# Cross attention with layer norm on one core: in odd steps the maximum's passes go to five visits instead of four, and VectorE's list is written anew

## The chip, the cores and the metric

The kernel runs on one core of a Trainium2 chip. The metric is the device time of one execution in microseconds; the number of record is the median of several runs. A span is the time from the first to the last recorded instruction of the one execution that the profiler took.

## What is computed

For each of 16 batches: 256 queries of width 256 attend to 77 keys with 16 heads of width 16, then an output projection, a residual and a layer norm.

```python
Q = (query @ Wq.T + bq).reshape(B, Sq, N_HEADS, D_K).transpose(0, 2, 1, 3)
K = (key_value @ Wk.T + bk).reshape(B, Skv, N_HEADS, D_K).transpose(0, 2, 1, 3)
V = (key_value @ Wv.T + bv).reshape(B, Skv, N_HEADS, D_K).transpose(0, 2, 1, 3)
scores = jnp.einsum('bhqd,bhkd->bhqk', Q, K) / np.sqrt(D_K)
attn = jax.nn.softmax(scores, axis=-1)
context = jnp.einsum('bhqk,bhkd->bhqd', attn, V).transpose(0, 2, 1, 3).reshape(B, Sq, D_MODEL)
x = context @ W_o.T + b_o + query
mu = jnp.mean(x, axis=-1, keepdims=True)
var = jnp.mean(jnp.square(x - mu), axis=-1, keepdims=True)
return (x - mu) / jnp.sqrt(var + LN_EPS) * ln_gamma + ln_beta
```

B is 16, Sq 256, Skv 77, D_MODEL 256, N_HEADS 16, D_K 16. All inputs and outputs are float32.

## The kernel before

The work is a software pipeline of steps s, written out as straight code for each engine. In step s the kernel makes the scores, the exponentials and part of the weighting of batch s, finishes weighting, normalizes and projects batch s-1, takes the residual and layer norm of batch s-2, stores batch s-3, and finds the row maxima of batch s+1. Queries are projected for two batches at once, in the even steps up to 12 (`project_q`). The odd steps up to 11 split the next x into two parts instead (`split_x`).

Precision is kept by splitting a float32 value into a high and a low part (`_h`, `_l`, or `hi`, `lo`), so one product is two or three matmuls. The keys of one half of the heads (f, of two) stand side by side in one packed row of 616 columns, five tiles of 128 rows (t). A pair of tiles is a unit, and a step has five units u, called visits of the scores here.

TensorE's list for a step is a loop over visits u and places (`part`) 0 to 3 in it. At places 0 and 1 it makes the two score tiles of the visit (`score_tile`, into `ps_s`). At places 2 and 3 of visit 1 it weights values with units 3 and 4 of the step before (`weigh`, into `ps_acc`); of visit 3 it weights units 0 and 1; of visit 4 unit 2. At (3, 1) it turns the context of the batch before (`turn_context`, into `ps_x`), and behind visit 4 it does the output projection (`project_out`). `next_q` in visits 0 and 1 of even steps projects queries. From step 4 on most score tiles are two matmuls instead of three (`merged`).

The maximum's passes j = 0 to 7 (`max_scores`, a matmul of 308 columns into one of two `ps_d` banks) are put among these by the table `tasks`, which says which pass follows which place. Pass j waits until VectorE has reduced maximum j-2, because it writes the same bank. The ninth task, DMAX, is the transposition of the eight maxima (`turn_maxima`); ScalarE writes its result beside the queries (`write_maxima`, ahead of exponential 4), and the next step's scores wait for that (`m_done`).

VectorE's list for a step is a row of calls: `denominators(f)` and `normalize(f)` for the two halves of the heads, eight times `max_of(j)`, `residual`, two `statistics`, `aggregate`, `context_lo_part` (the low part of the turned context, which `project_out` waits for), two `centre`, and `split_x`. Each engine works strictly through its own list and waits on semaphores. GpSimd makes the low part of each exponential (`p_l`, which `weigh` waits for) and parts of the layer norm.

Of the kernel before, what the change touches and what calls it, by code (L numbers as in the profile page):

```python
# [47 lines left out]
B, SQ, D, SKV, H = 16, 256, 256, 77, 16  # L48
# [5 lines left out]
QT = SQ // P  # L54
# [6 lines left out]
DMAX = QT * HALVES * 2  # L61
# [73 lines left out]
def cross_attention_kernel(nc, xT, x, cT, wqT, wkT, wvT, woT, bias_cols, bias_rows, ident,  # L135
                           minus_low, minus_high, out):
    ctx = ExitStack()
    with ctx:
# [3 lines left out]
        def sem(name):  # L142
            return ctx.enter_context(nc.semaphore(name))
# [95 lines left out]
        x_hi, x_lo = sem("x_hi"), sem("x_lo")  # L239
# [5 lines left out]
        pe_o, y_done = sem("pe_o"), sem("y_done")  # L245
        stats_done, var_done = sem("stats_done"), sem("var_done")
# [159 lines left out]
        def _(pe):  # L406
# [68 lines left out]
            def step(S, between={}):  # L475

                s = S.first
# [31 lines left out]
                def score_tile(u, n):  # L509

                    f, t = divmod(2 * u + n, TILES)
                    if n == 0:
                        S.wait(pe, exp16, UNITS, u - 1)
                        if s == 0 and u == 1:
                            pe.wait_ge(bo_done, 1)
                    if u == 0 and n == 0:
                        S.wait(pe, m_done, 1, 1)
                        S.wait(pe, q_lo_done, 1, 2 - s % 2)
                        if s == 0:
                            pe.wait_ge(minus_copied, 2 * (KSLOTS - 1) * 16)  # L520
                        elif s % 2 == 0 and s >= 4:
                            S.wait(pe, ld_twin[s // 2 % 2], 32, -32 * (s % 4), by=4)
                            S.wait(pe, ld_mix[s // 2 % 2], 16 * 4, -16 * 4 * (s % 4), by=4)
                    tile = slice(t * P, (t + 1) * P)
                    cols = slice(s % 2 * SQ, (s % 2 + 1) * SQ)
                    slot = s // 2 % 2
                    q = (q_low if t < LOW_TILES else q_high)[slot][:, f, cols]
                    o = ps_s[(UNITS * s + u) % 2][:, n, :]
                    mm(o, kblk[:, s % KSLOTS, f, 0, tile], q, True, False)
                    if s >= 4 and merged(t):  # L530

                        ins = mm(o, kblk[:, s % KSLOTS, f, 1, tile], q_mix[slot][:, f, t >= LOW_TILES, cols], False, True)
                    else:
                        mm(o, kblk[:, s % KSLOTS, f, 0, tile], q_lo[slot][:, f, cols], False, False)
                        ins = mm(o, kblk[:, s % KSLOTS, f, 1, tile], q, False, True)
                    if n == 1:
                        ins.then_inc(pe_s, 1)
# [66 lines left out]
                def next_q(f):  # L604
# [5 lines left out]
                    else:  # L610
# [5 lines left out]
                tasks = {(0, 0): 0, (0, 1): 1, (1, 0): 2, (1, 1): 3, (2, 0): 4, (2, 1): 5, (3, 0): 6, (3, 1): 7,  # L616
                         (4, 1): DMAX}
                if S.project_q and s > 0:
                    tasks = {(0, 0): 0, (0, 1): 1, (0, 2): 2, (1, 0): 3, (1, 2): 4, (2, 0): 5, (2, 2): 6, (3, 1): 7,
                             (4, 1): DMAX}  # L620
                for u in range(UNITS):
                    for part in range(4):
                        if part < 2 and S.scores:
                            score_tile(u, part)
                        if part >= 2 and u == 1 and S.output:
                            weigh(part + 1, 0, 1)
                            weigh(part + 1, 1, 1)
                        if part >= 2 and u == 3 and S.scores:
                            weigh(part - 2, 0, 0)
                            weigh(part - 2, 1, 0)  # L630
                        if part >= 2 and u == 4 and S.scores:
                            weigh(2, part - 2, 0)
                        if (u, part) == (3, 1) and S.output and s < B:
                            turn_context(0, 1)
                        if (u, part) in tasks and S.maxima:
                            j = tasks[u, part]
                            max_scores(j) if j < DMAX else turn_maxima()
                        if part == 1 and u < 2 and S.project_q:
                            next_q(u)
                    if u == 4 and S.output and s < B:  # L640
                        project_out(0, 1)
                    if u in between:
                        between[u]()
# [192 lines left out]
        def _(dve):  # L836
# [50 lines left out]
            def split_x():  # L887
                lo(xT_l[:], xT_raw[:], xT_h[:]).then_inc(x_lo, 1)
# [29 lines left out]
            def step(S, between={}):  # L918

                s = S.first  # L920
# [8 lines left out]
                def max_of(j):  # L929

                    n, t, f = j // 4, j // 2 % 2, j % 2
                    S.wait(dve, pe_d, DMAX, DMAX + j + 1)
                    if j == 0:
                        S.wait(dve, pe_m, 1, 1)
                    h0 = f * HH + n * DMAX_HEADS
                    v_.tensor_reduce(maxima[:, t, h0:h0 + DMAX_HEADS],  # L936
                                     ps_d[((DMAX + 1) * (s + 1) + j) % 2][:, 0:DMAX_HEADS * SKV]
                                     .rearrange("p (h k) -> p h k", k=SKV), AX.X, ALU.max).then_inc(max_done, 1)
                    if j in between:
                        between[j]()  # L940

                def denominators(f):


                    S.wait(dve, pe_e, UNITS, 0 if f else UNITS // 2 + 1 - UNITS)
                    v_.reciprocal(recip[:, f], accumulated(f)[:, :, :, DK]).then_inc(rec_done, 1)

                def normalize(f):

                    S.wait(dve, rec_done, HALVES, f + 1 - HALVES)  # L950
                    if f == 0:
                        S.wait(dve, pe_t, 1, -1)
                    v_.tensor_tensor(ctx_n[:, :, f * P:(f + 1) * P].rearrange("p t (h w) -> p t h w", w=DK),  # L953
                                     accumulated(f)[:, :, :, 0:DK],
                                     recip[:, f].unsqueeze(3).broadcast_to([P, QT, HH, DK]),
                                     ALU.mult).then_inc(norm_done, 1)

                def residual():

                    if s == 2:  # L960
                        dve.wait_ge(v_low, V_TASKS)
                    S.wait(dve, pe_o, 1, -1)
                    S.wait(dve, ld_x[s % 2], 8, -8 * (s % 2))
                    if not last:
                        S.wait(dve, centred, QT, -2 * QT)
                    v_.tensor_tensor(y_s.rearrange("p t d -> p (t d)"), ps_x[1][:],
                                     x_rows[:, s % 2].rearrange("p t d -> p (t d)"), ALU.add).then_inc(y_done, 1)

                def statistics(t):
                    v_.bn_stats(stats[:, t], y_s[:, t]).then_inc(stats_done, 1)  # L970

                def aggregate():

                    S.wait(dve, eps_added, 1, -2)
                    for t in range(QT):
                        v_.bn_aggr(meanvar[:, t], stats[:, t]).then_inc(var_done, 1)

                def centre(t):

                    o = s % 2  # L980
                    if t == 0:
                        if s == 2:
                            dve.wait_ge(ld_v[1], 16 * NSEG)
                        S.wait(dve, var_done, QT, -QT)
                        S.wait(dve, st_out[o], 8, -16 - 8 * o)
                    v_.scalar_tensor_tensor(result[:, o, t], y_s[:, t], meanvar[:, t, 0:1], gamma_sb,  # L986
                                            ALU.subtract, ALU.mult).then_inc(centred, 1)

                def context_lo_part(*halves):
                    f, n = halves[0], len(halves)  # L990
                    S.wait(dve, ctx_hi, 1, f if s == B else 0)
                    S.wait(dve, pe_o, 1, -1)
                    bank, at = context_turned(s, f)
                    lo(ctx_l[:, f:f + n], bank[:, at:at + n * SQ].rearrange("p (f q) -> p f q", q=SQ),
                       ctx_h[:, f:f + n]).then_inc(ctx_lo, 1)
# [5 lines left out]
                def when(on, *what):  # L1001
                    if on:
                        for fn, *args in what:
                            fn(*args)

                if last:
# [15 lines left out]
                        v_.scalar_tensor_tensor(r, r, rs_y[:, (B - 1) % 2, t:t + 1], beta_sb, ALU.mult, ALU.add).then_inc(finished, 1)  # L1022
                    return

                when(S.output, (denominators, 0))
                when(S.maxima, (max_of, 0))
                when(S.output, (normalize, 0))
# [155 lines left out]
```

## Time and profile before

| | before |
|---|---|
| median of 3 runs | 224.54 us (224.3 to 224.83) |
| profiled execution, its own time | 219.7 us |
| its span | 217.7 us |
| TensorE matmul busy | 199.0 us, 91% |
| VectorE busy | 177.3 us, 81% |
| ScalarE busy | 171.6 us, 79% |
| GpSimd busy | 158.2 us, 73% |

The profiled execution is one run and is shorter than the median of the others; durations are read from it. PE is TensorE's matmuls, PEld its weight loads, DVE VectorE, ACT ScalarE, POOL GpSimd. Records of one engine overlap, so the distance between two starts says more than a duration. All matmuls of the helpers share line 408; they are told apart by what they write.

### The profile page before, as it was taken

Reading aid. Unit: us, or ns where it says so; the run is one execution under the profiler, and the core shown is the slowest. Engines: PE = TensorE matmul, PEld = TensorE weight load, DVE = VectorE, ACT = ScalarE, POOL = GpSimd, SP = SyncE. Lnnn points to the kernel's source line nnn. Section 1 sums busy time; section 2 is a strip of 40 time slices with the busy share of each in tenths; the row PEclk is TensorE's granted clock in tenths of the full one; section 3 lists DMA queues with packets and bytes.
Section 4 is the critical chain, followed back from the end, with each engine's and each line's share of the span. In section 5 each row is a group of like instructions: output and inputs, shape, how many; then the busy total and the mean of one; then the engine's idle time right before and its main releaser. Section 6 shows DMA issues by size and latency. Waiting matters only on the chain.

```text
span 217.7 us, 6809 instructions
## 1 busy us (share of the span) xinstructions
PE 199.0 (91%) x2676; PEld 183.6 (84%) x2676; DVE 177.3 (81%) x385; ACT 171.6 (79%) x313; POOL 158.2 (73%) x148
## 2 busy tenths in 40 slices
PE   0999999899999999999999999999999999999840
PEld 0997898889899989998999899989998999898730
DVE  5699999555796897889788978897889788883794
ACT  4599569879768988897889888988898887888330
POOL 9999454694546866795679667966896679779943
PEclk9999999999999999999999999999999999999996
DMA  6947322413757954794469537954694179211022
GB/s 191 337 98 204 77 53 57 163 50 122 248 106 195 240 174 94 191 226 144 99 157 241 167 85 181 225 159 88 178 229 91 58 180 225 88 53 51 11 89 96
DMA packets 32968, 31.14 MB, mean 143 GB/s; under 512 B 11291, under 2 KB 27042, under 8 KB 32937
## 3 DMA queue, kind: packets, MB, share of 16 engines
q1 hardware_dynamic: 31704, 29.45, 52.6%
q10 hardware_dynamic: 1232, 1.26, 1.9%
q8 instruction: 21, 0.34, 0.7%
q14 instruction: 11, 0.08, 0.1%
HBM read 11.32 MB, written 4.19 MB: 71 GB/s over the span
## 4 chain that ended last, share of the span: by engine, by line
PE 64%; POOL 13%; issue 9%; DVE 7%; ACT 3%; DMA 2%; POOLq 0%; DVEq 0%; ACTq 0%
PE ps_x L408 20%; PE ps_s L408 17%; PE ps_acc L408 15%; PE ps_d L408 8%; POOL p_l L1127 8%; POOL result L1135 3%; PE ps_x L578 2%; DMA w_raw<-in_wkT 2%; POOL rs_y L1148 2%; DVE maxima L936 2%; PE ps_d L506 1%; DVE vrest L880 1%; DVE xT_l L841 1%; DVE c_l L841 1%; DVE ctx_n L953 1%
## 5 line engine op out<-in xcount | busy, mean ns | idle before, releaser
L1127 POOL TENSOR_TENSOR p_l<-p,p_h 128x512 f16<-128x512 f32 x80 | 95.4, 1199 | 44.9 <-ACT p_h L761 44.6
L936 DVE TENSOR_REDUCE maxima<-ps_d 128x4 f32<-128x308 f32 x128 | 57.2, 465 | 13.5 <-PE ps_d L408 12.2
L760 ACT ACTIVATE p<-ps_s 128x512 f32<-128x512 f32 x80 | 47.5, 594 | 16.7 <-PE ps_s L408 15.7
L761 ACT ACTIVATE p_h<-ps_s 128x512 f16<-128x512 f32 x80 | 47.4, 592 | 0.0
L408 PE MATMUL ps_acc<-vblk,p_h 128*128 128x34 bf16 (+1 forms) x960 | 47.0, 182 | 0.3 <-POOL p_l L1127 0.3
L408 PEld LDWEIGHTS ps_acc<-vblk,p_h 128*128 128x128 f16 x960 | 42.7, 96 | 4.5 <-issue 1.6
L408 PE MATMUL ps_acc<-vblk,p_l 128*128 128x34 bf16 (+1 forms) x640 | 45.0, 181 | 0.0
L408 PE MATMUL ps_s<-q_low,kblk 128*128 128x256 f32 x144 | 37.9, 283 | 1.1 <-issue 1.0
L408 PEld LDWEIGHTS ps_acc<-vblk,p_l 128*128 128x128 f16 x640 | 38.7, 96 | 0.0
L408 PEld LDWEIGHTS ps_s<-q_low,kblk 128*128 128x128 f32 x144 | 27.2, 189 | 2.1 <-issue 1.3
L986 DVE SCALAR_TENSOR_TENSOR result<-y,meanvar,rows_sb 128x256 f32<-128x256 f32 x30 | 28.7, 996 | 0.0
L408 PE MATMUL ps_s<-q_mix,kblk 128*128 128x256 f32 x96 | 26.4, 281 | 0.0
L408 PE MATMUL ps_s<-q_high,kblk 128*128 128x256 f32 x80 | 23.2, 313 | 0.0
L408 PE MATMUL ps_d<-kblk,q_high 128*128 128x308 f32 x64 | 22.4, 352 | 0.3 <-DVE maxima L936 0.2
L1135 POOL TENSOR_TENSOR result<-result,rows_sb 128x512 f32<-128x512 f32 x15 | 19.4, 1296 | 2.6 <-ACT result L802 2.6
L408 PE MATMUL ps_d<-kblk,q_low 128*128 128x308 f32 x64 | 20.8, 330 | 0.6
L841 DVE TENSOR_TENSOR ctx_l<-ps_x,ctx_h 128x512 fp32r<-128x512 f32 (+1 forms) x16 | 10.8, 674 | 9.1 <-ACT ctx_h L768 9.1
L408 PEld LDWEIGHTS ps_s<-q_mix,kblk 128*128 128x128 f32 x96 | 18.2, 189 | 0.0
L408 PE MATMUL ps_x<-wo_l,ctx_h 128*128 128x256 f32 x64 | 18.0, 282 | 0.0
L408 PE MATMUL ps_x<-wo_h,ctx_l 128*128 128x256 f32 x64 | 18.0, 282 | 0.0
L408 PE MATMUL ps_x<-wo_h,ctx_h 128*128 128x256 f32 x64 | 18.0, 282 | 0.0
L408 PE MATMUL ps_s<-q_lo,kblk 128*128 128x256 f32 x64 | 18.0, 281 | 0.0
(102 smaller groups left out, 498.1 us busy)
## 6 DMA issues: line engine op xcount, KB each, us to landing
xT_raw<-in_xT SPq DMA_DIRECT2D x8, 512.0 KB, 4.3
x_rows<-in_x SPq DMA_DIRECT2D x16, 256.0 KB, 3.8
out_dram<-result SPq DMA_DIRECT2D x15, 256.0 KB, 2.4
q_mix<-q_lo SPq DMA_DIRECT2D x12, 256.0 KB, 5.0
kblk<-kT SPq DMA_DIRECT2D x64, 38.5 KB, 2.2
kblk<-kblk SPq DMA_DIRECT2D x6, 256.0 KB, 3.3
q_mix<-q_low SPq DMA_DIRECT2D x6, 256.0 KB, 4.4
q_mix<-q_high SPq DMA_DIRECT2D x6, 256.0 KB, 5.9
```

The lines of the kernel that those rows point to most:

```text
L408: return nc.tensor.matmul(o, w, m, start=start, stop=stop, skip_group_check=True)
L506: ins = nc.tensor.transpose(max_bank(DMAX)[0:MROWS, t * P:(t + 1) * P], maxima[:, t, :], ident_sb[:])
L578: ins = nc.tensor.transpose(bank[:, at + qt * P:at + (qt + 1) * P], ctx_n[:, qt, f * P:(f + 1) * P], ident_sb[:])
L760: nc.scalar.activation(p32[:, n % P32SLOTS], ps_s[n % 2][:], ACT.Exp, scale=SCALE)
L761: nc.scalar.activation(p_h[:, n % PSLOTS], ps_s[n % 2][:], ACT.Exp, scale=SCALE).then_inc(exp16, 1)
L841: return v_.tensor_tensor(out_, whole, hi.bitcast(F32), ALU.subtract)
L880: v_.tensor_tensor(vrest[:, v % 2].rearrange("p b (f h w) -> p (b f) h w", h=HH, w=DK), ps_acc[v % 2][0:SKV, :].rearrange("p (c h w) -> p ...
L936: v_.tensor_reduce(maxima[:, t, h0:h0 + DMAX_HEADS], ps_d[((DMAX + 1) * (s + 1) + j) % 2][:, 0:DMAX_HEADS * SKV] .rearrange("p (h k) -> p ...
L986: v_.scalar_tensor_tensor(result[:, o, t], y_s[:, t], meanvar[:, t, 0:1], gamma_sb, ALU.subtract, ALU.mult).then_inc(centred, 1)
L1127: g_.tensor_tensor(p_l[:, n % PSLOTS], p32[:, n % P32SLOTS], p_h[:, n % PSLOTS], ALU.subtract).then_inc(rest16, 1)
L1135: g_.tensor_tensor(r, r, beta_sb.unsqueeze(1).broadcast_to([P, QT, D]), ALU.add).then_inc(result_done, 1)
L1148: g_.tensor_tensor(rs_y[:, slot], rs_v[:, slot], minus_half[:], ALU.pow).then_inc(root_done, 1)
```

## The change

The odd steps below 15, and step 14, get a table of their own. In it passes 2, 3 and 4, 5 and 6, and 7 follow the score tiles of visits 1, 2, 3 and 4, and the transposition stands at (4, 3), behind the weighting with unit 2 and right ahead of the output projection. In the even steps 2 to 12 pass 4 moves from (1, 2) to (1, 1). VectorE gets a list of its own for the odd steps 3 to 13; steps 1 and 14 keep the old list.

```diff
                 if S.project_q and s > 0:
-                    tasks = {(0, 0): 0, (0, 1): 1, (0, 2): 2, (1, 0): 3, (1, 2): 4, (2, 0): 5, (2, 2): 6, (3, 1): 7,
+                    tasks = {(0, 0): 0, (0, 1): 1, (0, 2): 2, (1, 0): 3, (1, 1): 4, (2, 0): 5, (2, 2): 6, (3, 1): 7,
                              (4, 1): DMAX}
+                elif 0 < s < B - 1:
+                    tasks = {(0, 0): 0, (0, 1): 1, (1, 0): 2, (2, 0): 3, (2, 1): 4, (3, 0): 5, (3, 1): 6, (4, 0): 7,
+                             (4, 3): DMAX}
...
+                if s % 2 == 1 and 2 < s < B - 1:
+                    denominators(0)
+                    max_of(0)
+                    normalize(0)
+                    max_of(1)
+                    residual()
+                    max_of(2)
+                    S.wait(dve, y_done, 1, -1)
+                    statistics(0)
+                    statistics(1)
+                    denominators(1)
+                    normalize(1)
+                    max_of(3)
+                    S.wait(dve, stats_done, QT, -QT)
+                    max_of(4)
+                    aggregate()
+                    max_of(5)
+                    max_of(6)
+                    context_lo_part(0, 1)
+                    max_of(7)
+                    centre(0)
+                    centre(1)
+                    if S.split_x:
+                        S.wait(dve, x_hi, 1, 5, by=2)
+                        split_x()
+                    return
```

Two places show what moves. The first is VectorE's list in step 7, from the residual to the centring. `maxima` is a maximum, `recip` the denominators, `ctx_n` the normalized context, `ctx_l` its low part once turned. Before:

```order
L966 TENSOR_TENSOR y<-ps_x,x_rows 128x512
L936 TENSOR_REDUCE maxima<-ps_d 128x4 x2
L970 BN_STATS stats<-y 128x6 x2
L946 RECIPROCAL recip<-ps_acc 128x16
L936 TENSOR_REDUCE maxima<-ps_d 128x4
L976 BN_AGGR meanvar<-stats 128x2 x2
L953 TENSOR_TENSOR ctx_n<-ps_acc,recip 128x2x128
L936 TENSOR_REDUCE maxima<-ps_d 128x4 x3
L841 TENSOR_TENSOR ctx_l<-ps_x,ctx_h 128x512
L986 SCALAR_TENSOR_TENSOR result<-y,meanvar,rows_sb 128x256 x2
```

The same stretch of VectorE's list in the changed kernel, whose line numbers are three higher:

```order
L969 TENSOR_TENSOR y<-ps_x,x_rows 128x512
L939 TENSOR_REDUCE maxima<-ps_d 128x4
L973 BN_STATS stats<-y 128x6 x2
L949 RECIPROCAL recip<-ps_acc 128x16
L956 TENSOR_TENSOR ctx_n<-ps_acc,recip 128x2x128
L939 TENSOR_REDUCE maxima<-ps_d 128x4 x2
L979 BN_AGGR meanvar<-stats 128x2 x2
L939 TENSOR_REDUCE maxima<-ps_d 128x4 x2
L844 TENSOR_TENSOR ctx_l<-ps_x,ctx_h 128x512
L939 TENSOR_REDUCE maxima<-ps_d 128x4
L989 SCALAR_TENSOR_TENSOR result<-y,meanvar,rows_sb 128x256 x2
```

Maximum 3 stands behind the statistics, the denominators and the second normalize now, and maximum 7 behind `ctx_l`.

The second place is the end of TensorE's list in step 7, from the last score matmul to the first of the output projection (`ps_x<-bo_parts`). Before:

```order
L408 MATMUL ps_s<-q_mix,kblk 128x256
L506 MATMUL ps_d<-ident_sb,maxima 32x128 x2
L408 MATMUL ps_acc<-vblk,p_h 128x34 x3
L408 MATMUL ps_acc<-vblk,p_l 128x34 x2
L408 MATMUL ps_acc<-vblk,p_h 128x34 x3
L408 MATMUL ps_acc<-vblk,p_l 128x34 x2
L408 MATMUL ps_acc<-vblk,p_h 128x34 x3
L408 MATMUL ps_acc<-vblk,p_l 128x34 x2
L408 MATMUL ps_acc<-vblk,p_h 128x34 x3
L408 MATMUL ps_acc<-vblk,p_l 128x34 x2
L408 MATMUL ps_x<-bo_parts,pick 128x256
```

The same end of TensorE's list in the changed kernel:

```order
L408 MATMUL ps_s<-q_mix,kblk 128x256
L408 MATMUL ps_acc<-vblk,p_h 128x34 x3
L408 MATMUL ps_acc<-vblk,p_l 128x34 x2
L408 MATMUL ps_acc<-vblk,p_h 128x34 x3
L408 MATMUL ps_acc<-vblk,p_l 128x34 x2
L408 MATMUL ps_acc<-vblk,p_h 128x34 x3
L408 MATMUL ps_acc<-vblk,p_l 128x34 x2
L408 MATMUL ps_acc<-vblk,p_h 128x34 x3
L408 MATMUL ps_acc<-vblk,p_l 128x34 x2
L506 MATMUL ps_d<-ident_sb,maxima 32x128 x2
L408 MATMUL ps_x<-bo_parts,pick 128x256
```

The transposition (L506) has moved behind the weighting with unit 2.

## Rows read from the trace of the kernel before

**Rows 1.** Busy time by stretch, step 7: length, engines, clock, DMA.
```profile
core 0: us, PE busy (x) PEld busy (x) DVE busy (x) ACT busy (x) POOL busy (x), PEclk, DMA share, GB/s
110.93:120.56 9.63, 9.53 (x152) 8.92 (x151) 8.29 (x20) 8.60 (x17) 8.04 (x8) 1.00 0.94 222
```

**Rows 2.** TensorE's timeline in step 7: start, us, instruction.
```profile
110.93 0.28 PE L408 MATMUL ps_s<-q_low,kblk 128*128 128x256 f32 x1
...
111.17 0.31 PE L408 MATMUL ps_d<-kblk,q_low 128*128 128x308 f32 x1
111.31 0.28 PE L408 MATMUL ps_s<-q_low,kblk 128*128 128x256 f32 x1
...
112.76 0.41 PE L408 MATMUL ps_d<-kblk,q_low 128*128 128x308 f32 x1
113.01 0.26 PE L408 MATMUL ps_acc<-vblk,p_h 128*128 128x51 bf16 x3
...
114.06 0.36 PE L408 MATMUL ps_s<-q_high,kblk 128*128 128x256 f32 x1
...
114.38 0.30 PE L408 MATMUL ps_d<-kblk,q_high 128*128 128x308 f32 x1
...
115.32 0.41 PE L408 MATMUL ps_d<-kblk,q_high 128*128 128x308 f32 x1
...
115.93 0.60 PE L578 MATMUL ps_x<-ident_sb,ctx_n 128*128 128x128 f32 x4
...
116.51 0.24 PE L408 MATMUL ps_acc<-vblk,p_h 128*128 128x34 bf16 x3
...
118.09 0.38 PE L506 MATMUL ps_d<-ident_sb,maxima 128*32 128x128 f32 x2
...
118.82 0.36 PE L408 MATMUL ps_x<-bo_parts,pick 128*128 128x256 f32 x1
...
120.56 0.28 PE L408 MATMUL ps_s<-q_low,kblk 128*128 128x256 f32 x1
```

**Rows 3.** The list of waits: engine waiting, for whom, total us, times, longest.
```profile
PEld ps_d L408 <- DVE maxima L936: 4.9, 21, 0.4
```

**Rows 4.** VectorE's timeline in step 7, with the idle time ahead in brackets.
```profile
111.52 0.48 DVE L936 TENSOR_REDUCE maxima<-ps_d 128x4 f32<-128x308 f32 x1 [0.75 <-PE ps_d L408]
...
112.24 0.47 DVE L936 TENSOR_REDUCE maxima<-ps_d 128x4 f32<-128x308 f32 x1
112.62 0.68 DVE L966 TENSOR_TENSOR y<-ps_x,x_rows 128x512 f32<-128x512 f32 x1
113.22 0.86 DVE L936 TENSOR_REDUCE maxima<-ps_d 128x4 f32<-128x308 f32 x2
113.99 0.74 DVE L970 BATCH_NORM_STATS2 stats<-y 128x6 f32<-128x256 f32 x2
114.65 0.24 DVE L946 RECIPROCAL recip<-ps_acc 128x16 f32<-128x16 f32 x1
114.81 0.46 DVE L936 TENSOR_REDUCE maxima<-ps_d 128x4 f32<-128x308 f32 x1
...
115.33 0.39 DVE L953 TENSOR_TENSOR ctx_n<-ps_acc,recip 128x256 f32<-128x256 f32 x1
...
117.73 0.69 DVE L841 TENSOR_TENSOR ctx_l<-ps_x,ctx_h 128x512 fp32r<-128x512 f32 x1 [0.55 <-ACT ctx_h L768]
118.34 1.78 DVE L986 SCALAR_TENSOR_TENSOR result<-y,meanvar,rows_sb 128x256 f32<-128x256 f32 x2
```

**Rows 5.** VectorE's timeline from step 14 into step 15.
```profile
193.76 1.40 DVE L986 SCALAR_TENSOR_TENSOR result<-y,meanvar,rows_sb 128x256 f32<-128x256 f32 x1
195.08 0.24 DVE L946 RECIPROCAL recip<-ps_acc 128x16 f32<-128x16 f32 x1
195.36 0.43 DVE L953 TENSOR_TENSOR ctx_n<-ps_acc,recip 128x256 f32<-128x256 f32 x1
```

**Rows 6.** GpSimd's timeline at the end of step 14.
```profile
193.49 1.39 POOL L1127 TENSOR_TENSOR p_l<-p,p_h 128x512 f16<-128x512 f32 x1
195.93 1.17 POOL L1127 TENSOR_TENSOR p_l<-p,p_h 128x512 f16<-128x512 f32 x1 [1.05 <-ACT p_h L761]
```

## The prediction

> **What bounds the kernel now.** I read the stretches first. In the odd step shown, from 110.93 to 120.56, TensorE is busy for 9.53 of 9.63 us, at a granted clock of 1.00 (the 2.4 GHz level) [rows 1]; no other engine passes 8.92. So TensorE sets the length of a step. Its "busy" hides waits, though. The timeline of its matmuls shows them as distances between starts [rows 2]. All times below are counted from the step's start (110.93 is 0). Two score matmuls take 0.24 (110.93 to 111.17), so 0.12 each, and an unhindered pass of the maximum takes 0.14 (111.17 to 111.31). Pass 3 starts at 1.83 and the next instruction at 2.08 (113.01): a pass that had to wait costs 0.25, since its weights are loaded only then. Pass 6 starts at 4.39 and so ends at 4.64. The list of waits puts 4.9 us in 21 waits of weight loads for ps_d on VectorE's maxima [rows 3]. The places are a queue of two: pass j needs the bank that maximum j-2 has emptied.
>
> VectorE's own timeline [rows 4] gives its prices, as distances between starts: maximum 0.39, normalize 0.33 (it stands between the maxima of 111.52 and 112.24, 0.72 less 0.39), residual 0.60, two statistics 0.66, denominators 0.16. A maximum starts 0.35 after its pass's start (111.17, 111.52). A pass that waits is released 0.51 after the start of the maximum that it waits for (114.81, 115.32). Where normalize stands right behind its denominators, it starts 0.28 behind them, not 0.16 (195.08, 195.36) [rows 5].
>
> **The odd steps 5 to 13, walked through.** The new table moves passes 3 to 7 one place down each: 3, 4 into visit 2, 5, 6 into visit 3, 7 into visit 4. The transposition goes behind weigh(2).
>
> TensorE, in the new order: passes 0 to 2 stay, pass 2 still ends near 1.36. Two score matmuls to 1.60, and weigh(3), weigh(4) follow at once; they take 1.05 (113.01 to 114.06), to 2.65 instead of 3.13. So far 0.48 is gained: pass 3 with its wait is gone from here. Then score tile 0.32 (114.06 to the next pass, with 0.08 for the change from short to long weight loads), pass 3, tile 0.24, pass 4, tile 0.24: TensorE reaches pass 5 at 3.73.
>
> VectorE: maximum 0, normalize, maximum 1 and residual are as before, so maximum 2 starts at 2.29 (113.22). Now follow the statistics at 2.68, denominators at 3.34, normalize at 3.62, and only at 3.95 maximum 3. Pass 5 needs just that one: it is released at 3.95 + 0.51 = 4.46, and TensorE stands 0.73. Pass 5 ends at 4.71, where pass 6 ended at 4.64 before. **The 0.48 is given back, and 0.07 more.** The spread removes the wait for the fourth maximum and makes one of the same end, because normalize(1), 0.33 and its 0.12, was moved ahead of maximum 3. That normalize was not awaited so early: the turning of the context at 5.00 before [rows 2] now comes at 5.07.
>
> From there the rest runs as before with 0.05 to 0.07 on it, until visit 4. Pass 7 adds 0.14 there. weigh(2) then takes its 0.51, and TensorE would be at the transposition at 7.9. This one waits for maximum 7, which VectorE now does behind context_lo. context_lo started at 6.80 (117.73), held by ScalarE's ctx_h [rows 4]; now 6.86. It takes 0.61 (117.73, 118.34) [rows 4], maximum 7 starts at 7.47 and releases the transposition at 7.98. That is another 0.1. Transposition 0.2 to 0.3, then the output projection, 1.74 (118.82 to 120.56), perhaps less 0.08, since its first weight load is no longer behind short ones. The step ends at 9.86 to 9.96 instead of 9.63: **+0.23 to +0.33, I take +0.27, five times (steps 5, 7, 9, 11, 13), +1.35.** The next step's scores wait for the maxima's write by ScalarE, two activations behind the transposition; they end some 0.1 ahead of the projection's end, so I put nothing there.
>
> **Step 3** is longer by unmerged score matmuls, 0.12 for each of eight tiles, which cover most of the wait at pass 5: +0.1.
>
> **Step 14** has the new table but VectorE's old list, since the new one holds for odd steps above 2. There maximum 3 waits for pass 3, which comes at 2.97: start 3.32, then statistics 3.71, denominators 4.37, maximum 4 4.53, aggregate, normalize(1) at 5.07 (0.52 behind maximum 4's start, as at 114.81 to 115.33, with the row of normalize at 0.4 long). The context is turned at 5.5 instead of 5.0, and TensorE's weigh(0) follows at 6.2 instead of 5.58. Pass 7 comes at 7.5, maximum 7 starts at 7.86, and context_lo is now behind it: 8.25, done 0.69 later, so the projection starts at 9.0 instead of 7.89. The step ends 1.1 later. The transposition itself is at 8.4 instead of 7.16, and exponential 4 follows ScalarE's maxima, which GpSimd's last p_l of the step waits for (1.05 idle for p_h at 195.93) [rows 6]. The p_l of step 15 stand behind that one in GpSimd's order, so the tail takes the larger number. **+1.2.**
>
> **Step 1** has the old list too, without statistics and residual. Normalize(1) is late by some 0.25, pass 7 adds 0.14, and context_lo behind maximum 7 holds the projection: pass 7's start + 0.35 + 0.39 + 0.69 + 0.05 = 1.48, against 1.24 of TensorE's own way there (0.14, 0.36, 0.54, 0.2). **+0.65.**
>
> **Even steps 2 to 12.** Pass 4 leaves the middle of weigh(3), weigh(4), where it cost some 0.22 (0.14, and 0.08 for the change of weight loads as at 114.06), and stands ahead of the second query projection. Maximum 2 releases it there just about when TensorE comes (pass 2, + 0.35 + 0.51 = 0.86, against 0.14 + 0.36 + 0.14 + 0.24 = 0.88, and its weights want to load 0.12 earlier), so it costs 0.14 to 0.25. VectorE's list is as it was, and weigh(4)'s end still releases its denominators. Six steps, -0.15 in all; bounds -0.6 and +0.2.
>
> **Sum.** 1.35 + 0.1 + 1.2 + 0.65 - 0.15 = +3.15. The profiled execution took 219.7 (a span of 217.7 and 2.0 around it), and would take 222.85. The median of the runs is 224.54; the same 3.15 on it gives 227.7.
>
> **A cost that I put at nothing.** Behind maximum 7 VectorE centres twice and splits x, which the query projection of the next step needs. They start 0.44 later. In the trace the second centre takes 1.40, the p_l beside it 1.39 where p_l alone takes 1.17 [rows 5, 6]: one of the pair pays for that p_l. When the pair starts later, the first should pay and the second be free, since the next p_l waits for exponential 4; the pair would end where it did. The Trainium skill, SBUF — State Buffer, section "SBUF: two separate sides", calls the pair of ports that VectorE and GpSimd share an exclusive lock, held for the whole instruction by whoever starts first. By that rule the lateness is absorbed, as in my sum; if both paid in part instead, the projection would wait, which is the third case below.
>
> **The cases.**
> - Forecast, chance 0.77: 226.3 to 229.3.
> - *Faster*, 0.06. VectorE is ready for pass 5 when TensorE comes: maximum 3 would have to start by 3.1, 0.85 earlier than its list allows by the rows. Pass 5 at 3.73 then costs 0.14 and the odd step ends by VectorE's and ScalarE's way at some 9.15, -0.48 in five steps, -2.4; with +1.85 of steps 1 and 14 and nothing in step 3 that is -0.55 to -0.7: 223.9. For it speaks that 0.48 is really free until 3.13; against it, that every instruction of VectorE ahead of maximum 3 has its length in the rows.
> - *The lock's cost shows*, 0.08: x's split ends 0.44 later, and four or five query projections wait 0.3 each: +1.3, 229.0.
> - *Steps 1 and 14 cost little*, because something behind them waits longer than my rows show: +1.3 alone, 225.8; chance 0.05. For step 1 TensorE's starts leave no idle time behind it; for step 14 GpSimd's tail speaks against it.
> - *No change*, 0.04: the waits move and nothing is added, which asks for a 0.25 gain in the even steps too (their better bound), and the case before: 224.6.
>
> The range reaches from the case of two cheap steps to a dear step 14 with the lock's cost: 225.5 to 229.7. A difference under 0.2%, 0.45 us, can't be told from none in this kernel. Slower than that in the first, third and fourth case, 0.90; faster 0.06; same 0.04.
>
> **What will show it.** In the odd steps from 5 on, weigh(3) starts near 1.6; TensorE's third pass costs 0.14 without a wait; the wait sits at pass 5, 0.6 to 0.8 long, released by maximum 3; VectorE's normalize(1) stands ahead of maximum 3 and nobody waits for it. The transposition starts near 8.0 and the step is 9.9 long. Step 14 lasts 10.7, with the context turned at 5.5 and the projection held by ctx_l; step 1 0.65 longer. The clock stays at 1.00. The forecast is wrong if pass 5 doesn't wait, if the two centres cost twice a p_l, or if steps 1 and 14 keep their lengths.

## The result and the profile after

The changed kernel is slower: median 225.76 us (222.81 to 228.18, 8 runs) beside 224.51 us (219.56 to 225.16, 8 runs) of the kernel before, ratio 1.0143, 95% interval 1.0088 to 1.0197. Some executions of either kernel take about 5 us longer than the rest, in unlike parts of the two sets, so both ranges are wide and the medians differ by only 1.25, while the ratio is taken from the shorter ones. The two profiled executions took 222.8 and 219.7 us; their spans are 220.8 and 217.7, so +3.1; the granted clock is 1.00 in all the stretches compared below.

The first view is the busy time by stretch: steps 1, 3, 7, 8 and 14 of the changed kernel. Behind the start and end stands the length, then each engine's busy us and instructions, the granted clock, the DMA share and GB/s.

```profile
43.91:54.68 10.77, 10.49 (x159) 9.76 (x159) 6.12 (x14) 8.33 (x16) 7.26 (x7) 1.00 0.32 95
67.26:77.42 10.16, 10.04 (x160) 9.66 (x159) 8.42 (x20) 8.20 (x16) 7.84 (x8) 1.00 0.85 207
111.59:121.52 9.93, 9.34 (x153) 8.86 (x151) 8.30 (x20) 8.18 (x16) 7.83 (x8) 1.00 0.91 215
121.52:133.67 12.15, 12.15 (x164) 11.08 (x163) 10.38 (x24) 11.00 (x21) 8.08 (x8) 1.00 0.43 116
187.67:198.55 10.88, 9.78 (x152) 8.79 (x151) 7.61 (x21) 8.43 (x17) 7.84 (x8) 1.00 0.16 51
```

The same view of the kernel before for steps 1 and 14 (step 7 is in [rows 1]):

```profile
43.94:54.09 10.15, 10.15 (x158) 9.85 (x159) 6.46 (x14) 8.60 (x16) 7.22 (x7) 1.00 0.29 87
...
185.97:195.58 9.61, 9.50 (x152) 8.89 (x151) 8.24 (x21) 7.80 (x16) 8.05 (x8) 1.00 0.18 58
```

TensorE does the same work in step 7 and is busy 0.19 us less in a step that is 0.30 us longer: what was added is waiting. The same reading for every step, from the first score matmul of one step to that of the next, gives this balance (the lengths are rounded from three decimals and can differ by 0.01 from those of a view):

| steps | before | after | difference | predicted |
|---|---|---|---|---|
| 1 | 10.15 | 10.77 | +0.62 | +0.65 |
| 3 | 10.11 | 10.17 | +0.06 | +0.1 |
| 5 | 9.86 | 9.92 | +0.06 | +0.27 |
| 7, 9, 11, 13 | 9.63 to 9.66 | 9.92 | +1.12 in all | +1.08 |
| 2 to 12, even, together | 73.35 | 73.21 | -0.14 | -0.15 |
| 14 | 9.61 | 10.88 | +1.27 | +1.1 |

They sum to +3.0; the rest of the 3.1 lies behind step 14, in the tail (22.10 before, 22.24 after).

TensorE's timeline in step 7, start, us, instruction and in brackets the idle time ahead. It answers to [rows 2].

```profile
111.59 0.28 PE L408 MATMUL ps_s<-q_low,kblk 128*128 128x256 f32 x1
...
113.19 0.25 PE L408 MATMUL ps_acc<-vblk,p_h 128*128 128x51 bf16 x3
...
114.24 0.37 PE L408 MATMUL ps_s<-q_high,kblk 128*128 128x256 f32 x1
...
115.20 0.28 PE L408 MATMUL ps_s<-q_mix,kblk 128*128 128x256 f32 x1
116.07 0.41 PE L408 MATMUL ps_d<-kblk,q_high 128*128 128x308 f32 x1 [0.59 <-DVE maxima L939]
...
116.67 0.60 PE L578 MATMUL ps_x<-ident_sb,ctx_n 128*128 128x128 f32 x4
...
119.61 0.39 PE L506 MATMUL ps_d<-ident_sb,maxima 128*32 128x128 f32 x2
119.76 0.36 PE L408 MATMUL ps_x<-bo_parts,pick 128*128 128x256 f32 x1
...
121.52 0.36 PE L408 MATMUL ps_s<-q_low,kblk 128*128 128x256 f32 x1
```

Weighing starts at 1.60 of the step (113.19), 0.48 earlier than before. The pass at 116.07, 4.48 of the step, is the first with an idle time in brackets. It starts 0.87 behind the score matmul ahead of it (115.20), where 0.12 is usual, so the wait is 0.75; the brackets show less, since they count from that matmul's recorded end. VectorE's timeline in the same step, against [rows 4], says why:

```profile
114.27 0.74 DVE L973 BATCH_NORM_STATS2 stats<-y 128x6 f32<-128x256 f32 x2
114.93 0.24 DVE L949 RECIPROCAL recip<-ps_acc 128x16 f32<-128x16 f32 x1
115.21 0.42 DVE L956 TENSOR_TENSOR ctx_n<-ps_acc,recip 128x256 f32<-128x256 f32 x1
115.55 0.85 DVE L939 TENSOR_REDUCE maxima<-ps_d 128x4 f32<-128x308 f32 x2
...
118.48 0.69 DVE L844 TENSOR_TENSOR ctx_l<-ps_x,ctx_h 128x512 fp32r<-128x512 f32 x1 [0.55 <-ACT ctx_h L771]
119.09 0.47 DVE L939 TENSOR_REDUCE maxima<-ps_d 128x4 f32<-128x308 f32 x1
119.47 1.26 DVE L989 SCALAR_TENSOR_TENSOR result<-y,meanvar,rows_sb 128x256 f32<-128x256 f32 x2
```

Maximum 3 starts at 115.55, 0.34 behind the second normalize, and the pass that needs its bank follows 0.52 later. Maximum 7 (119.09) stands behind `ctx_l` and lets the transposition go at 119.61, 0.52 later again. The list of waits, engine waiting, for whom, total us, times, longest, holds fewer and longer waits than [rows 3]:

```profile
PEld ps_d L408 <- DVE maxima L939: 6.1, 14, 0.8
...
PE ps_d L408 <- DVE maxima L939: 3.2, 6, 0.6
```

### The profile page after: what moved, and what is told of

It is laid out like the page before. It is cut to its first block, busy times and chain, and to the rows that moved or that the text cites. A ratio compares the mean times of both kernels' runs of the same rounds, so it can differ in the third digit from the quotient of the medians.

```text
span 220.8 us, 6803 instructions
## 1 busy us (share of the span) xinstructions
PE 198.2 (90%) x2676; PEld 183.0 (83%) x2676; DVE 174.7 (79%) x385; ACT 172.4 (78%) x313; POOL 156.4 (71%) x148
## 3 DMA queue, kind: packets, MB, share of 16 engines
q10 hardware_dynamic: 1232, 1.26, 1.9%
## 4 chain that ended last, share of the span: by engine, by line
PE 51%; POOL 15%; DVE 14%; issue 11%; ACT 5%; DMA 2%; POOLq 0%; DVEq 0%; ACTq 0%
PE ps_x L408 19%; PE ps_s L408 11%; PE ps_acc L408 11%; POOL p_l L1156 9%; PE ps_d L408 6%; DVE maxima L939 4%; POOL result L1164 3%; PE ps_x L578 2%; DMA w_raw<-in_wkT 2%; POOL rs_y L1177 2%; DVE stats L973 1%; DVE y L969 1%; DVE ctx_n L956 1%; PE ps_d L506 1%; DVE vrest L883 1%
## 5 line engine op out<-in xcount | busy, mean ns | idle before, releaser
L1156 POOL TENSOR_TENSOR p_l<-p,p_h 128x512 f16<-128x512 f32 x80 | 93.7, 1176 | 49.8 <-ACT p_h L764 48.7
L939 DVE TENSOR_REDUCE maxima<-ps_d 128x4 f32<-128x308 f32 x128 | 58.3, 467 | 20.4 <-PE ps_d L408 18.6
L408 PE MATMUL ps_acc<-vblk,p_h 128*128 128x34 bf16 (+1 forms) x960 | 46.5, 182 | 0.5 <-POOL p_l L1156 0.3
L408 PEld LDWEIGHTS ps_acc<-vblk,p_h 128*128 128x128 f16 x960 | 42.0, 96 | 4.5 <-issue 1.6
L408 PE MATMUL ps_s<-q_low,kblk 128*128 128x256 f32 x144 | 38.5, 287 | 1.1 <-issue 1.0
L989 DVE SCALAR_TENSOR_TENSOR result<-y,meanvar,rows_sb 128x256 f32<-128x256 f32 x30 | 24.6, 860 | 0.0
L408 PE MATMUL ps_s<-q_high,kblk 128*128 128x256 f32 x80 | 23.7, 313 | 0.0
L408 PE MATMUL ps_d<-kblk,q_low 128*128 128x308 f32 x64 | 19.9, 315 | 0.1
L782 ACT ACTIVATE q_low<-ps_d,shift 32x512 fp32r<-32x512 f32 x16 | 10.8, 677 | 9.6 <-PE ps_d L506 9.1
```

Of the source, the lines that this page charges most:

```text
L408: return nc.tensor.matmul(o, w, m, start=start, stop=stop, skip_group_check=True)
L782: nc.scalar.activation(q_low[nb // 2 % 2][low_rows, :, cols], m, add, bias=shift[low_rows, 0:1])
L939: v_.tensor_reduce(maxima[:, t, h0:h0 + DMAX_HEADS], ps_d[((DMAX + 1) * (s + 1) + j) % 2][:, 0:DMAX_HEADS * SKV] .rearrange("p (h k) -> p ...
L1156: g_.tensor_tensor(p_l[:, n % PSLOTS], p32[:, n % P32SLOTS], p_h[:, n % PSLOTS], ALU.subtract).then_inc(rest16, 1)
```

## The experiments

Each kernel is compared by its step lengths, read as above, at the granted clock 1.00; a span is named where nothing ahead of step 2 differs. The eight kernels of the first experiments were executed once each, the three with the exchanged transfers twelve times. Where neither the edits nor a wait for `q_mix` touch a step, its length agrees within some 0.03 from one execution to the next.

### What the edits cost one by one

**The table in the odd steps 3 to 13 only**, so that it and VectorE's new list cover the same steps.

```diff
-                elif 0 < s < B - 1:
+                elif 2 < s < B - 2:
```

> The changed kernel, but steps 1 and 14 have the old table again (they have the old VectorE list already). My theory: these two steps cost 0.62 and 1.27 of the 3.1 us because their new table meets the old list, and GpSimd's tail 0.1 more; both steps go back to their old lengths (10.15 and 9.61) and the span goes from 220.8 to 218.8. Rival: the steps are long because of what the odd steps 3 to 13 hand to them; then step 14 stays above 10.5 and the span above 220.3.

The span is 219.0. Step 2 starts at 54.09 as before the change, step 14 is 9.67 long, and the odd steps between keep their 9.91 to 9.93. The stretch of step 14:

```profile
187.16:196.83 9.67, 9.64 (x152) 8.94 (x151) 7.99 (x20) 8.57 (x17) 8.06 (x8) 1.00 0.17 57
```

I had expected 218.8. So 1.8 of the 3.1 us came from steps 1 and 14, where the new table meets the old list.

**The even steps' move alone**, on the kernel before.

```diff
-                    tasks = {(0, 0): 0, (0, 1): 1, (0, 2): 2, (1, 0): 3, (1, 2): 4, (2, 0): 5, (2, 2): 6, (3, 1): 7,
+                    tasks = {(0, 0): 0, (0, 1): 1, (0, 2): 2, (1, 0): 3, (1, 1): 4, (2, 0): 5, (2, 2): 6, (3, 1): 7,
```

> The kernel before with one edit alone: in the even steps 2 to 12 pass 4 stands at (1, 1) instead of (1, 2). My theory: it costs 0.24 there with its wait, as it cost 0.23 between the weightings, so the span is 217.5 to 217.7 (217.7 before). Rival: the pass ahead of the second query projection delays ScalarE's queries and what follows, 0.1 or more in each of six steps: 218.3 or more.

The span is 217.6. Step 2 is 12.59 instead of 12.68, steps 4 to 12 are 12.07 to 12.19 (12.06 to 12.18): -0.09 in all six, nothing that matters. TensorE's timeline in step 8 shows what the pass costs at its new place:

```profile
123.59 0.40 PE L408 MATMUL ps_d<-kblk,q_high 128*128 128x308 f32 x1
123.84 0.39 PE L408 MATMUL ps_x<-xT_h,wq_h 128*128 128x512 f32 x1
```

0.25 between the starts, the price of a pass that waited [rows 2], in place of some 0.22 amid the weighing.

**VectorE's old list in all steps**, under the new table.

```diff
-                if s % 2 == 1 and 2 < s < B - 1:
+                if False:
```

> The changed kernel with its new table, and the old VectorE list in all steps. My theory: the odd steps 5 to 13 behave as step 14 does (10.88 long, the context turned at 5.5 and the projection held by ctx_l behind maximum 7) instead of 9.93, and step 3 loses some 0.5: span 225 to 226.3. Rival: the new list is what costs, and the table by itself gains the wait at pass 3; then the steps 5 to 13 are shorter than 9.9 and the span is under 220.8.

The odd steps 5 to 13 are 10.75 to 10.78 long. Beside the kernel before, the table alone costs 1.10 to 1.13 in each of steps 7 to 13 (step 14 of the changed kernel: 1.27), and the new list pays back some 0.85 of it. Step 3 took 11.27, 1.10 more than in the changed kernel, where I had expected some 0.5; with it and a start of step 2 that came 1.3 later the span was 227.0, above the range that I gave. The stretch of step 7:

```profile
114.78:125.55 10.77, 9.68 (x153) 8.80 (x152) 8.05 (x20) 8.73 (x17) 7.85 (x8) 1.00 0.85 200
```

### The wait at pass 5

**Maximum 3 ahead of the denominators.** My theory puts the 0.73 down to the denominators and normalize(1) standing ahead of maximum 3. A rival is that TensorE merely arrives early and the next bank or the context would hold it anyway.

```diff
                     statistics(1)
+                    max_of(3)
                     denominators(1)
                     normalize(1)
-                    max_of(3)
```

> The changed kernel, but in the new VectorE list maximum 3 stands ahead of denominators(1) and normalize(1). My theory: pass 5 waits only because of the 0.61 of these two, so its wait falls from 0.77 to some 0.2 and it ends near 4.1 instead of 4.7 in steps 5 to 13; the context is turned near 4.5. The steps end near 9.4 by TensorE, but the query projection behind steps 5, 7, 9 and 11 is then held by the low part of x, at 10.5 instead of 10.76. Sum 0.3 x 4 + 0.5 in step 13: span near 219.1 (220.8 with the change). Rival: the late transposition sets the step's length; then the wait only moves to visit 4 and the span is 220.3 or more.

TensorE's weight loads in step 7, then VectorE:

```profile
120.32 0.19 PEld L408 LDWEIGHTS ps_d<-kblk,q_high 128*128 128x128 f32 x1 [0.17 <-DVE maxima L939]
...
124.13 0.11 PEld L506 LDWEIGHTS ps_d<-ident_sb,maxima 128*32 128x32 f32 x2 [0.24 <-DVE maxima L939]
```

```profile
119.81 0.46 DVE L939 TENSOR_REDUCE maxima<-ps_d 128x4 f32<-128x308 f32 x1
...
123.00 0.69 DVE L844 TENSOR_TENSOR ctx_l<-ps_x,ctx_h 128x512 fp32r<-128x512 f32 x1 [0.74 <-ACT ctx_h L771]
```

The wait at pass 5, read by starts in step 7, shrinks from 0.75 to 0.13, the context is turned at 4.48 of the step instead of 5.08, and steps 7, 9 and 13 take 9.56, less than the 9.63 and more of before the change. I had expected some 9.4; the steps don't get there, because `ctx_l` is still held by ScalarE, and maximum 7 behind it holds the transposition (0.24). Step 11 took 10.05; the next experiments show why. This execution also lost 5.8 us ahead of step 2 (last section), so its span of 224.9 says nothing of the edit; steps 2 to 14 took 142.73, where the changed kernel took 143.87 and the kernel before 141.49.

**Both mends**, the edits of the first and the third experiment together.

> The changed kernel with the new table only in steps 3 to 13 and with maximum 3 ahead of denominators(1) and normalize(1). My theory: the costs of the change add up and can be taken off apart. Steps 1 and 14 are 10.15 and 9.6 to 9.7 long, the odd steps 5 to 13 9.56 against 9.63 before and 9.92 with the change, step 3 9.85. Span 217.0 to 217.4 (217.7 before), if the clock is at its higher level throughout. Rival: what GpSimd and ScalarE are behind with after the late transposition comes back in steps 14 and 15; then step 14 is over 9.8 and the span 217.9 or more.

Steps 7, 9, 11 and 13 are 9.55 to 9.57 long, as expected, but the span is 218.4, above the 217.0 to 217.4 of the expectation and not lower than before. Step 3 gave it back, 10.91 instead of 10.11, and step 5 stayed at 9.86. Views of step 3, the stretch, the list of waits, SyncE's queue and the transfer from issue to landing, in this kernel and, in the last line, in the kernel before:

```profile
66.70:77.61 10.91, 10.01 (x160) 9.61 (x159) 9.37 (x21) 8.96 (x17) 7.98 (x9) 1.00 0.82 204
```

```profile
PE ps_s L408 <- DMA q_mix<-q_high: 0.9, 1, 0.9
```

```profile
70.81 1.23 SPq L310 DMA_DIRECT2D q_mix<-q_high  x1
```

```profile
q_mix<-q_high SPq DMA_DIRECT2D x1, 256.0 KB, 6.7
...
q_mix<-q_high SPq DMA_DIRECT2D x1, 256.0 KB, 4.6
```

Step 4's first scores waited for `q_mix`, a DMA issued at 70.81 and landed only 6.7 later, near 77.5. It was issued no later in its step than before the change (4.11, and 4.17 before), but took 6.7 where it had taken 4.6. That differs from one execution to the next: step 3 took 9.85 in the third experiment, which has the same lists there, and 10.39, 9.83 and 9.83 in the next three. What makes the transfer slow was not tested. A quicker odd step runs into the next thing that comes late.

### The next thing late: the lock, the low part of x, and q_mix

**x split ahead of the centring.** If the projection of the next step waits for the low part of x, this frees it.

```diff
-                    centre(0)
-                    centre(1)
                     if S.split_x:
                         S.wait(dve, x_hi, 1, 5, by=2)
                         split_x()
+                    centre(0)
+                    centre(1)
```

> The kernel of both mends, and VectorE splits x ahead of the two centrings. My theory: the query projection behind an odd step waits for the low part of x at 10.4 from the odd step's start, a little later than TensorE comes; with the split first it no longer waits, so the even steps 6 to 12 start their projection 0.05 to 0.1 earlier, but VectorE reaches their first maxima later, and pass 4 then waits longer by as much. Span 216.8 to 217.4. Rival: the split is what held the pair of steps; then 0.2 is gained in each of four and the span is under 216.6.

Steps 8, 10 and 12 are 0.06 or 0.07 shorter (step 10: 12.11 instead of 12.18), since the first query projection no longer waits for the low part of x. Steps 7, 9 and 13 take 9.55, and step 11 takes 10.07, with a wait for `q_mix` behind it. With that and step 3, and a start of step 2 that came 1.4 later, the span was 219.5 and not the 216.8 to 217.4 expected.

**Pass 7 in visit 3**, `(3, 3): 7` for `(4, 0): 7`, with maximum 7 ahead of `context_lo_part`, on top of both mends.

> The kernel of both mends, with pass 7 at (3, 3) and maximum 7 ahead of context_lo. My theory: the transposition no longer waits for maximum 7 behind context_lo (0.3 there), so an odd step ends near 9.35 by TensorE; but the query projection behind steps 5 to 11 still waits for the low part of x, and the gain shows in step 13 alone: span 216.8 to 217.2. Rival: context_lo, 0.35 later, holds the output projection instead; then the odd steps stay at 9.5 or more.

Steps 7, 9 and 13 drop to 9.46 to 9.49 (step 11, with its wait, is 10.08), but steps 8 and 10 rise to 12.30 and 12.27: the pair 7 and 8 takes 21.76, where it took 21.77. The 0.10 and 0.07 saved are waited out at once in the query projection, for the low part of x. The span was 218.4, for an expected 216.8 to 217.2.

**Both of these.**

> Both of these together: pass 7 at (3, 3), maximum 7 ahead of context_lo, x split ahead of the centrings. My theory: the two holds are in series, so only together do they give something: the query projection starts near 10.15 from the odd step's start, 0.25 to 0.3 earlier than before in four pairs of steps, of which the later maxima of the even step take back up to half. Span 215.9 to 216.8. Rival: VectorE is the bound of the pair by then; the span stays within 0.2 of the kernel of both mends.

Now a pair takes 21.66 (9.46 and 12.20 for steps 7 and 8; 9.51 and 12.11 give 21.62), so 0.11 to 0.12 is gained (steps 9 and 10 took 21.74 with both mends alone), less than half of the 0.25 to 0.3 expected. Step 11 took 10.18, by `q_mix` once more.

**The transfer of q_mix ahead of the result's store.** In the kernel before, SyncE's queue in step 8 reads:

```profile
130.86 0.39 SPq L382 DMA_DIRECT2D out_dram<-result  x1
131.29 0.59 SPq L315 DMA_DIRECT2D q_high<-kblk  x1
...
136.06 1.22 SPq L310 DMA_DIRECT2D q_mix<-q_high  x1
```

The store waits for VectorE's and GpSimd's layer norm, and the copies for the queries, which are ready earlier, wait behind it in the same queue. The edit exchanges two blocks of SyncE's list and changes no transfer:

```diff
-                if S.store:
-                    ...
                 if S.project_q and s >= 2:
                     ...
                     load_mix(slot)
+                if S.store:
+                    ...
```

It was tried on the last kernel, on the one with both mends, and on the kernel before the change.

> The kernel of e9 (both mends, pass 7 in visit 3, x split ahead of the centrings), and in the even steps the DMA queue issues the query mix ahead of the store of the result, behind whose wait it stood. My theory: the long odd steps of the last four runs (10.05 to 10.18 for step 11, 10.9 for step 3, 9.8 for step 5) are waits of the next step's first scores for the transfer of q_mix; issued some 2 us earlier it lands in time. The odd steps 5 to 13 are then 9.45 to 9.5 each, and the time is 0.4 to 1.0% under the kernel before. Rival: the transfers are short of bandwidth, not issued late; then step 5 or 11 stays over 9.75.

> The kernel of both mends alone, with the query mix issued ahead of the store. My theory: all odd steps 5 to 13 at 9.56, step 3 at 9.85, no wait for q_mix; 0.3 to 0.5% under the kernel before, 0.1 to 0.4% over the other kernel of this call. Rival: as there.

> The kernel before with the query mix issued ahead of the store, and nothing else. My theory: there the transfer is late only for step 6, by 0.23 (step 5 is 9.86 long where 7 to 13 are 9.65), so step 5 falls to 9.65 and the time stays within 0.2%. Rival: the DMA queue's order holds every pair of steps; then the other odd steps get shorter as well and the time falls by over 0.4%.

The last kernel with the exchange, in steps 3, 5, 7 and 8:

```profile
67.78:77.61 9.83, 9.83 (x160) 9.59 (x159) 8.19 (x19) 8.10 (x16) 7.87 (x8) 1.00 0.87 216
...
89.75:99.23 9.48, 9.48 (x152) 8.79 (x151) 8.06 (x18) 8.39 (x16) 7.86 (x8) 1.00 0.80 209
...
111.40:120.86 9.46, 9.46 (x152) 8.80 (x151) 8.07 (x18) 8.38 (x16) 7.85 (x8) 1.00 0.79 206
120.86:133.06 12.20, 12.20 (x165) 11.01 (x163) 10.65 (x26) 10.79 (x21) 8.11 (x8) 1.00 0.49 118
```

TensorE's records cover the whole of these steps, and no odd step from 5 on is longer than 9.49, step 11 included. From step 5 on the last copy of `q_mix` is issued 1.0 to 1.7 into the odd step, where it was 3.3 to 4.1 in the kernel before, and takes no longer to land than there (5.0 to 5.9, and 4.6 to 6.1). So these waits came from the issue and not from the rate, which answers the rival there. Step 3 is another case: step 2 has no store, so the exchange moves nothing ahead of its copies, and its 9.83 is what two of the four kernels with both mends and the old order also took. Steps 2 to 14 sum to 140.25 where they took 141.49 before. Both kernels beat the kernel before, by some 0.4%: ratio 0.9958 (0.9926 to 0.9991) for this one, 0.9964 (0.9937 to 0.9990) for both mends with the exchange, whose steps are 9.54 to 9.57 from 5 on and 9.85 in step 3, as expected. The two intervals overlap almost wholly: that pass 7 in visit 3 and the earlier split of x add anything is seen in the step lengths (140.25, and 140.91 without them) and not in the times.

The exchange on the kernel before gives 1.0015 (0.9992 to 1.0038). Step 5 falls from 9.86 to 9.64 as expected, but the store now comes late:

```profile
89.74:99.38 9.64, 9.54 (x153) 8.92 (x151) 7.80 (x20) 8.63 (x17) 7.84 (x8) 1.00 0.87 222
99.38:111.70 12.32, 12.32 (x165) 11.01 (x163) 10.73 (x24) 10.48 (x20) 8.32 (x8) 1.00 0.54 129
```

```profile
135.97 0.93 SPq L393 DMA_DIRECT2D out_dram<-result  x1
```

```profile
DVE result L986 <- DMA out_dram<-result: 0.8, 2, 0.5
```

The store of step 8 is issued 2.4 into step 9 (135.97) and no longer in step 8 (130.86), and VectorE waits for it before it may overwrite `result`. Its first centring starts later than before, by 0.6 in step 5 and 0.3 in step 9 (the two waits of the list), 0.1 in step 11 and 0.04 in step 7, and the split of x behind it by 0.18, 0.19, 0.18 and 0.05. The even steps behind them are longer by about as much: step 6 by 0.19 (12.32, 12.13 before), step 10 by 0.20, step 12 by 0.19, step 8 by 0.07, nearly all of it ahead of the first product with the low part of x. That this wait is the whole reason for the longer even steps is read from these starts; no run took it away alone.

## Why the prediction was right

- **Pass 5.** Predicted released at 4.46 with a wait of 0.73; measured 4.48 and 0.75 to 0.78, released by maximum 3. Moving that maximum took 0.6 of the wait away, which shows the cause. The rival "faster" asked for a maximum 3 before 3.1; it came at 3.96.
- **The end of the odd step.** Context turned 5.08 (5.07), transposition 8.02 (7.98), length 9.93 (9.86 to 9.96). Steps 7, 9, 11 and 13 grew by 0.27 to 0.29, in the middle of the range of +0.23 to +0.33. Step 5 grew by only 0.06: before, step 6's first scores had waited 0.23 for `q_mix` there, which the longer step now hides (the exchange of the transfers took that wait away and left 9.64). That is why five steps gave 1.18 and not 1.35; I had taken step 7 for all five.
- **Step 14.** +1.27 for a predicted +1.1 in length, and 0.14 in the tail for a predicted 0.1. The context turned at 5.66, not 5.5, and the projection started at 9.12, not 9.0. Weight loads, step 14 after the change, the middle line the turning, the last one the projection held by `ctx_l`:

```profile
191.70 0.19 PEld L408 LDWEIGHTS ps_d<-kblk,q_high 128*128 128x128 f32 x1 [0.24 <-DVE maxima L939]
...
193.33 0.42 PEld L578 LDWEIGHTS ps_x<-ident_sb,ctx_n 128*128 128x128 f32 x4 [1.08 <-DVE ctx_n L956]
...
196.79 0.19 PEld L408 LDWEIGHTS ps_x<-bo_parts,pick 128*128 128x128 f32 x1 [0.47 <-DVE ctx_l L844]
```

- **Step 1** +0.62 (0.65), **step 3** +0.06 (0.1), **even steps** -0.14 in all (-0.15). The even edit alone gives -0.09, nearly all of it in step 2; my six equal gains of some 0.03 were right in their sum and not in their place.
- **The costs put at nothing.** The first score matmul behind an odd step costs 0.19 instead of 0.12 (121.52 to 121.71), which I had excluded; that it waits there for the maxima's write is inferred, from ScalarE's write ending at 121.41, 0.11 ahead of it. It is offset, since the query projection no longer waits 0.10 for the low part of x (121.32 to 121.65 before, 122.35 to 122.58 after). The centring started 0.47 later in its step (119.47 less 111.59, against 118.34 less 110.93), and the pair took 1.26 instead of 1.78: centres of 0.87 and 0.47, where before they took 0.48 and 1.39. Splitting x ended at 10.28 of the step, 10.33 before. The lateness is absorbed. By the rule of the Trainium skill, SBUF — State Buffer, section "SBUF: two separate sides", one whole instruction waits for the other's lock and not both for a part; the trace agrees, with one long centre of the two in either kernel.
- **The sum.** +3.15 predicted, +3.1 in the span; the ratio of 1.0143 on 224.5 is +3.2. That it fits so closely is in part luck: the 0.17 too much in the five odd steps and the 0.2 too little in step 14 and the tail cancel. The forecast of 227.7 lies 1.9 above the measured median, since I added the 3.15 to 224.54 and the medians differ by only 1.25. So the median of 225.76 falls outside the first case (226.3 to 229.3) and on the 225.8 of the fourth, in which steps 1 and 14 cost little. That is a coincidence: these two steps cost 0.62 and 1.27, and taking the table from them gave 1.8 back. The mechanism is judged by the step lengths, and not by where the median lies in the range.

## What to carry to other kernels

Spreading producers over more slots removes waits only if the consumer's list is in step with them: walk both lists to the first bank that is awaited, and ask which instruction ahead of it nobody awaits yet. Where a condition on steps picks the table and another picks the list, check the steps in which only one holds; here two of fifteen gave 1.8 of 3.1 us. And when a step gets shorter, look at the queue of transfers for the next thing that is late: the 0.07 to 0.17 gained per odd step was lost in single waits of 0.2 to 1.1 us for `q_mix`. Those behind steps 5 and 11 went when its copies no longer stood behind the store; the one behind step 3 has no store ahead of it, and was a transfer that took 6.7 instead of 4.6.

## What the runs showed of the hardware

The execution of the third experiment (maximum 3 first) started step 2 at 59.91 instead of 54.09. The busy time by stretch, first of that kernel, then of the kernel before:

```profile
20.00:25.00 5.00, 1.41 (x7) 0.96 (x6) 5.00 (x4) 2.20 (x5) 3.38 (x3) 0.94 0.26 76
25.00:30.00 5.00, 4.75 (x19) 4.77 (x20) 3.70 (x8) 2.10 (x4) 0.68 (x1) 0.50 0.43 94
```

```profile
20.00:25.00 5.00, 4.59 (x31) 3.92 (x29) 5.00 (x7) 3.68 (x7) 3.61 (x2) 1.00 0.51 135
25.00:30.00 5.00, 4.59 (x29) 3.90 (x30) 5.00 (x12) 2.31 (x4) 2.22 (x2) 1.00 0.38 60
```

TensorE was busy for 1.41 of 5 us, because its weight loads waited 4.1 us for VectorE's `c_l` (0.7 in the kernel before), and the granted clock then fell to 0.50, the 1.2 GHz level, for a stretch of 6.8 us. Three other executions among the experiments had such a stretch of 3.4 us at that place, behind waits for `c_l` of 1.9, 2.1 and 4.1 us.

The clock is not the whole of the 5.8 us that step 2 came later. At half the clock a stretch of 6.8 us can cost at most 3.4, an estimate that takes all of TensorE's work in it as twice as long. And one of the three others, the kernel with pass 7 in visit 3 and x split first, started step 2 at 58.88, 4.8 later than the kernel before, with a stretch of 3.4 us, which can cost at most 1.7. The lateness begins ahead of the clock's fall, on VectorE, where `c_l` stands behind two copies into `kblk`. VectorE's timeline there, first of the third experiment, then of the kernel before:

```profile
15.71 3.58 DVE L897 CAST kblk<-vblk 32x768 fp32r<-32x768 f32 x1
19.32 3.82 DVE L898 CAST kblk<-vblk 32x464 fp32r<-32x464 f32 x1
```

```profile
15.25 0.77 DVE L894 CAST kblk<-vblk 32x768 fp32r<-32x768 f32 x1
16.05 2.82 DVE L895 CAST kblk<-vblk 32x464 fp32r<-32x464 f32 x1
```

The same two copies took 7.4 us instead of 3.6, and `c_l` started at 23.67 instead of 19.39. In the other three executions with a stretch at the lower level the two copies took 4.7, 4.9 and 7.4 us, and in all those without one 3.5 to 3.8. So the late start of step 2 grows from these two copies, through the wait for `c_l` and then the clock. What holds the copies is not settled: GpSimd works beside them on `vblk` and `vparts`, and whether they wait for it was tested by no run.
